# Carry order, paired state sums, packed-weight loads and fillers in a selective-scan block with a 4-bit FFN

**Profile.** The page is one execution under the profiler, slowest core; times in us unless marked ns, Lnnn a source line. Parts: engine busy times, 40 slices in busy tenths (PEclk is TensorE's granted clock), DMA queues, the critical chain, the costliest instruction groups (busy, mean ns, idle before and its releaser), DMA issues.

```text
span 319.5 us, 4895 instructions; the slowest of 8 cores (313.0 to 319.5 us)
## 1 busy us (share of the span) xinstructions
PE 279.7 (88%) x1639; PEld 191.7 (60%) x1639; DVE 259.3 (81%) x320; ACT 197.6 (62%) x409; POOL 204.2 (64%) x196
## 2 busy tenths in 40 slices
PE   6799988889795998998989789689996789999994
PEld 2377745434461755665656456366654679888993
DVE  3599997977988689999998999994959697797732
ACT  3486667776995668597699984646705344444421
POOL 2286761487769719959499698645103577977850
PEclk9999999987997799997997989979997699999999
DMA  6934403699000000000000000000057216345101
GB/s 101 272 96 129 147 25 91 145 286 362 4 0 0 2 1 1 2 0 2 0 2 2 0 2 0 0 2 0 27 139 204 81 52 185 96 127 159 52 0 66
DMA packets 12320, 22.87 MB, mean 72 GB/s; under 512 B 2413, under 2 KB 3925, under 8 KB 12168
## 3 DMA queue, kind: packets, MB, share of 16 engines
q1 hardware_dynamic: 12296, 22.57, 25.4%
HBM read 21.60 MB, written 0.96 MB: 71 GB/s over the span
## 4 chain that ended last, share of the span: by engine, by line
PE 34%; DVE 23%; ACT 15%; issue 11%; POOL 9%; DMA 5%; SPq 3%; DVEq 0%; POOLq 0%; ACTq 0%
PE bank L736 8%; ACT bank L1023 5%; POOL gain L1489 4%; PE bank L700 4%; PE bank L51 4%; PE bank L714 4%; PE bank L52 4%; PE bank L53 4%; DVE bank L1288 3%; DVE xc L1199 3%; DMA x_raw<-x 2%; DVE e_hist L1275 2%; DVE q L1389 2%; DVE prod L1298 2%; ACT bank L1010 1%
## 5 line engine op out<-in xcount | busy, mean ns | idle before, releaser
L1288 DVE TENSOR_TENSOR_SCAN bank<-bank,gain 128x1024 f32<-128x1024 f32 x32 | 73.3, 2292 | 9.8 <-ACT bank L1023 6.3
L1489 POOL TENSOR_TENSOR gain<-dtu_o,bb 128x1024 f32<-128x1024 f32 x32 | 75.2, 2357 | 6.7 <-DVE bank L1288 6.5
L736 PE MATMUL bank<-prod,ident 128*128 128x256 f32 x256 | 69.0, 417 | 2.0 <-DVE prod L1298 2.0
L736 PEld LDWEIGHTS bank<-prod,ident 128*128 128x128 f32 x256 | 50.9, 205 | 25.5 <-DVE prod L1298 10.0
L1023 ACT ACTIVATE bank<-dt,a_neg 128x255 f32<-128x255 f32 x128 | 53.0, 463 | 0.0
L1275 DVE TENSOR_TENSOR e_hist<-bank,dtu_t 128x1024 f32<-128x1024 f32 x32 | 38.8, 1214 | 11.7 <-ACT bank L1010 11.3
L700 PE MATMUL bank<-a_diag,tail_dt 32*128 32x512 f32 x128 | 36.4, 660 | 10.4 <-DVE e_hist L1275 10.2
L1010 ACT ACTIVATE bank<-bank 128x1024 f32<-128x1024 f32 x32 | 32.3, 1010 | 18.3 <-PE bank L700 18.3
L1298 DVE TENSOR_TENSOR prod<-bank,cc 128x1024 f32<-128x1024 f32 x32 | 38.9, 1214 | 0.6
L1537 POOL TENSOR_TENSOR wg_lo<-q,wg_hi 128x512 fp32r<-128x512 f32 (+1 forms) x14 | 17.0, 1225 | 23.6 <-ACT wg_hi L1120 23.5
L51 PE MATMUL bank<-xt_hi,wg_hi 128*128 128x256 f32 (+1 forms) x88 | 25.5, 290 | 1.5 <-DVE xt_lo L1409 1.5
(11 more groups left out here) (201 smaller groups left out, 601.3 us busy)
## 6 DMA issues: line engine op xcount, KB each, us to landing
wraw<-w_in SPq DMA_DIRECT2D x16, 256.0 KB, 4.5
q<-qw_gu SPq DMA_DIRECT2D x12, 256.0 KB, 3.7
bb<-bc_scratch SPq DMA_DIRECT2D x4, 512.0 KB, 8.4
cc<-bc_scratch SPq DMA_DIRECT2D x4, 512.0 KB, 13.0
wo<-w_out SPq DMA_DIRECT2D x1, 2048.0 KB, 18.9
q_late<-qw_gu SPq DMA_DIRECT2D x8, 256.0 KB, 3.8
q_late<-qw_d SPq DMA_DIRECT2D x6, 256.0 KB, 4.2
x_raw<-x SPq DMA_DIRECT2D x4, 256.0 KB, 7.2
```

The source lines that it names most:

```text
L736: last = pe.matmul(yp, ident[:, :], prod[:, s % RP, n, :], start=False, stop=(g4 == NG4 - 1 and n == 3))
L1288: dve.tensor_tensor_scan(state[s % 2], state[s % 2], gain[:, s % RG].rearrange("p n t -> p (n t)"), 0.0, ALU.mult, ALU.add).then_inc(h_don ...
L1489: pool.tensor_tensor(gain[:, s % RG], dtu_o[:, d % 2:d % 2 + 1, :].broadcast_to([P, 4, OWN]), bb[:, 4 * g4:4 * g4 + 4, :], ALU.mult).then_ ...
```

**Old kernel.**

| what | value |
|---|---|
| time, median of 3 runs | 322.44 us (321.06 to 324.08) |
| the profiled execution's own time | 321.66 us |
| its span, slowest core (core 1) | 319.5 us (cores: 313.0 to 319.5) |
| busy PE / DVE / ACT / POOL | 279.7 / 259.3 / 197.6 / 204.2 us |
| scan (L1288), 32 of 128x1024 | 73.3 us, 2292 ns each |
| product with C (L1298), weighting (L1275), 32 each | 38.9, 38.8 us, about 1214 ns each |
| gains on POOL (L1489), 32 | 75.2 us, 2357 ns each |
| identity sums on PE (L736) | 69.0 us; a slot's four take 1.89 us |
| softplus add on POOL (L355), 128x512 | 1265 ns each |
| granted TensorE clock, 60 to 80, 100 to 120, 240 to 250 us | 0.83, 0.83, 0.69 |
| granted TensorE clock, 244 to 252 us, in stretches of 2 us | 0.50 each; 252 to 254 us 0.51, then 1.00 |
| DMA, the first packed weights: issued, first unpacked | 234.5 us, 237.8 us |

**Reference program.**

```python
x = x + mamba(_layernorm(x))          # x: (4, 512, 512)
x = x + ffn(_layernorm(x))

# mamba: D_IN = 1024 channels, N = 16 states, K = 4 taps, R = 32
proj = h @ W_in.T;  x, gate = proj[..., :D_IN], proj[..., D_IN:]
x = silu(causal_conv(x, conv_w) + conv_b)
ts, Bm, Cm = split(x @ W_x.T), each through rms_forward
dt = softplus(ts @ W_dt.T + b_dt);  A = -exp(A_log)
state = state * exp(dt_t[..., None] * A) + (dt_t * u_t)[..., None] * B_t   # along the tokens
y = einsum('bdn,bn->bd', state, C_t) + x * D
return (y * silu(gate)) @ W_out.T

# ffn: 4-bit weights, W = scale[g_idx] * (nibble - (zero[g_idx] + 1))
inter = x @ w_gu;  gate, up = inter[..., :1376], inter[..., 1376:]
return (silu(gate) * up) @ w_d
```

**Modification.** SyncE issues the group indices before the convolution's weights, and the first four packed weights as soon as the last contraction is done. TensorE turns a tile's carry as before, but that of the last tile right behind its contraction; it computes the arguments of unit 10 and the gate of tile 4 at the start of slot 5; two filler matmuls ahead of the loop go, and twice two come ahead of the FFN. ScalarE copies the turned carries in another order around the decays. GpSimd adds the products of two state pairs in slots 28 to 30, so that TensorE sums two there and not four; it also takes the small index operations from VectorE and adds some carries a slot ahead. VectorE unpacks the zero points in two operations where it had eight, and unpacks three packed weights ahead of the last gate of y and the fourth behind it. The core of the diff:

```diff
--- before.py
+++ after.py
+    PAIRED = range(GROUPS - NG4, GROUPS - 1)
+    EARLY_EXP = CATCH_UP + 5
...
@@ SyncE
+                for s, rows_at in GROUP_PARTS:
+                    sp.dma_start(gi[s, :], g_idx[:, rows_at].rearrange("o (p c) -> (o p) c", c=IDX_C)).then_inc(
+                        index_in, 16)
...
+                sp.wait_ge(contracted, DT)
+                for i in range(RQ_FIRST):
+                    load_q(i)
                 sp.wait_ge(pad_zero, len(padded))
...
-                sp.wait_ge(contracted, DT)
-                for i in range(RQ_FIRST):
-                    load_q(i)
...
@@ TensorE
-                    pe.wait_ge(prod_done, s + 1)
+                    pe.wait_ge(*((paired, PAIRED.index(s) + 1) if s in PAIRED else (prod_done, s + 1)))
...
-                    for n in range(4):
+                    count = 2 if s in PAIRED else 4
+                    for n in range(count):
                         last = pe.matmul(yp, ident[:, :], prod[:, s % RP, n, :], start=False,
-                                         stop=(g4 == NG4 - 1 and n == 3))
+                                         stop=(g4 == NG4 - 1 and n == count - 1))
...
-                pe.wait_ge(tdtu_done, 2)
-                keep_busy(2)
                 for s in range(1, GROUPS + 1):
+                    if s == CATCH_UP:
+                        arguments(EARLY_EXP)
+                        gate(LATE_GATES)
                     for h in UNITS_AT.get(s, ()):
-                        arguments(h)
+                        if h != EARLY_EXP:
+                            arguments(h)
                     if 0 <= s - 1 < GROUPS:
                         sum_group(s - 1)
                     for d in at_slot(s, 1):
-                        if d:
+                        if 0 < d < DT - 1:
                             turn_carry(d)
                     if s == 2:
                         turn_gain(2)
...
                         if d >= 3:
                             turn_gain(d)
                     for d in at_slot(s, LEAD_DT - 1):
-                        if d in GATE_TILES:
+                        if d in GATE_TILES[1:]:
                             gate(d + 1)
                     for d in at_slot(s, 2):
                         if d:
                             contract(d, 0)
                             contract(d, 1)
+                            if d == DT - 1:
+                                turn_carry(d)
                     for d in at_slot(s, LEAD_DT):
                         dt_product(d)
                     for d in OUT_SLOTS.get(s, ()):
...
+
+                def keep_busy_ffn(n):
+
+                    for _ in range(n):
+                        pe.matmul(dp[0], ident[:, :], wo[:, 0, :], start=True, stop=True)
+
                 pe.wait_ge(x1_done, TM)
                 for i in range(3, 5):
                     pick(i)
+                keep_busy_ffn(2)
                 pe.wait_ge(member_done, 1)
                 for k in range(KH):
                     for t in range(TM):
...
                         last.then_inc(tp2_done, 1)
                 for i in range(5, UP):
                     pick(i)
+                keep_busy_ffn(2)
                 pe.wait_ge(hi2_done, KH)
                 pe.wait_ge(lo2_done, KH)
 
@@ ScalarE
                 exponentials(3)
                 copy_turned(1)
                 decays(0)
-                skip_diagonal(0)
                 exponentials(4)
                 copy_carry_t(0)
                 copy_carry(0)
+                skip_diagonal(0)
                 for s in range(GROUPS):
                     for h in UNITS_AT.get(s, ()):
-                        exponentials(h)
+                        if h != EARLY_EXP:
+                            exponentials(h)
                     for d in at_slot(s, 1):
-                        if d:
-                            copy_carry(d)
+                        if 0 < d < DT - 1:
+                            copy_carry_t(d)
                     if s < GROUPS - 1:
                         decays(s + 1)
+                    for d in at_slot(s, 1):
+                        if 0 < d < DT - 1:
+                            copy_carry(d)
+                    if s == CATCH_UP - 1:
+                        exponentials(EARLY_EXP)
                     if s == 0:
                         softplus_parts(2)
                     if s == 1:
...
                     for d in at_slot(s, LEAD_DT - 1):
                         if d >= 3:
                             softplus_logs(d)
-                        if d in GATE_TILES:
+                        if d in GATE_TILES[1:]:
                             gate_raw(d + 1)
+                    if s == CATCH_UP:
+                        gate_raw(LATE_GATES)
                     for d in at_slot(s, LEAD_TURN):
                         if d >= 3:
                             copy_turned(d)
...
                     for d in at_slot(s, 2):
                         if d:
                             skip_diagonal(d)
-                            copy_carry_t(d)
+                            if d == DT - 1:
+                                copy_carry_t(d)
+                                copy_carry(d)
                     for d in at_slot(s, LEAD_DT):
                         if d >= 3:
                             softplus_parts(d)
...
                                ACT.Copy).then_inc(member_done, 1)
                 norm_std(act, norm2)
                 act.preload_act_table_set(SILU_SET)
-                for i in range(2, 4):
-                    split_ffn(i)
                 for k in range(KH):
+                    if k % 2 == 0:
+                        split_ffn(2 + k // 2)
                     act.wait_ge(tp2_done, k // 2 + 1)
                     act.activation(x2_hi[:, k, :], tp2[k], ACT.Copy).then_inc(hi2_done, 1)
                 for i in range(4, UP):
@@ VectorE
-                    if m == 0:
-                        dve.wait_ge(index_in, 32)
...
-                        for j in range(QC):
-                            dve.tensor_scalar(zn[:, :].rearrange("g (c j) -> g c j", j=QC)[:, :, j], zw[:, :],
-                                              4 * j, 15, ALU.logical_shift_right,
-                                              ALU.bitwise_and).then_inc(nibble_done, 1)
+                        dve.wait_ge(pad_blank, 2)
+                        dve.tensor_tensor(zn[:, :].rearrange("g (c j) -> g c j", j=QC),
+                                          zw[:, :].unsqueeze(2).broadcast_to([QROWS, P // QC, QC]),
+                                          by_nibble[:, :].rearrange("g (c j) -> g c j", j=QC),
+                                          ALU.logical_shift_right).then_inc(nibble_done, 1)
                     if m == 5:
-                        dve.wait_ge(nibble_done, QC)
+                        dve.wait_ge(nibble_done, 1)
+                        dve.tensor_scalar(zn[:, :], zn[:, :], 15, None, ALU.bitwise_and).then_inc(nibble_done, 1)
+                        dve.wait_ge(nibble_done, 2)
...
                     if s % NG4 == 1 and s >= NG4 and not late_gate:
                         gate_y(s // NG4 - 1)
                     scan_group(s)
+                    mine = UNITS_AT.get(s, ())
+                    if late_gate:
+                        weighted(EARLY_EXP)
                     for d in at_slot(s, LEAD_TURN):
                         if d >= 3:
                             tail_sums(d)
-                    mine = UNITS_AT.get(s, ())
-                    for h in mine[:1]:
-                        weighted(h)
+                    if not late_gate:
+                        for h in mine[:1]:
+                            weighted(h)
                     if s == 2:
                         tail_sums(2)
                     read_group(s)
...
                     if down:
                         w = w.bitcast(F32)
                         dve.tensor_tensor(w, packed(i), z[0:kk, 0:nn], ALU.subtract).then_inc(sub_done, 1)
-                    if i + 1 < len(units):
+                    if KH - 1 <= i and i + 1 < len(units):
                         nibbles(i + 1)
                     if down:
                         dve.wait_ge(sub_done, sum(unit[0] for unit in units[:i + 1]))
                     dve.tensor_tensor(packed(i).bitcast(F32), w, s[0:kk, 0:nn], ALU.mult).then_inc(weight_done, 1)
 
                 dve.wait_ge(shift_done, 1)
-                nibbles(0)
+                for i in range(KH - 1):
+                    nibbles(i)
                 gate_y(DT - 1)
+                nibbles(KH - 1)
                 for i in range(2):
                     weight(i)
                 dve.wait_ge(xr_in, 16)
@@ GpSimd
+                pool.iota(by_nibble[:, :], pattern=[[0, P // QC], [4, QC]], base=0,
+                          channel_multiplier=0).then_inc(pad_blank, 1)
...
+                pool.wait_ge(index_in, 32)
+                for s, _ in parts:
```

(41 more changed lines are left out.)

**Predicted.** The prediction took VectorE's pace to bound the scan loop, with its waits removable. Savings of 2.0 + 4.5 + 0.8 + 2.2 + 0.5, 10 us off 322.4, gave 312.4; it predicted 312.5 us, range 307 to 319.

**Effect.** Faster: a run takes 0.93% less time than it did.

| | before | changed | ratio, 95% interval |
|---|---|---|---|
| time, median | 323.0 us (14 runs) | 319.66 us (14 runs) | 0.9907 (0.988 to 0.9934) |
| span of the profiled execution, slowest core | 319.5 us | 317.6 us | |
| mean span of the 8 cores | 316.1 us | 315.0 us | |

A forecast was written before the change was run, and what follows sets the result against it.

The forecast's parts named there:

- Slot 28: Scan loop: last carry turned right behind its contraction, so the decays start about 216.2; 1.8 to 2.2 us back.
- 4 to 5 us of VectorE's other loop waits: Scan loop: unit of slot 5 ahead, head fillers gone and carries reordered take 4 to 5 of 17 us of waits.
- the round through the argument bank: Scan loop: weighting, four passes and exponential through the one bank; claimed to be the rest of the waits, which stays.
- Clock: Only ahead of the FFN: granted 0.50 from 244 to 254 us, to be held by fillers; no loop term.
- Adding pairs of products on GpSimd in slots 28 to 30: Loop's end: pairing halves TensorE's 1.89 us sum of slot 30, behind a GpSimd add of about 1.3 us; 0.4 us.
- Packed weights sooner: Last gate: weights issued before the zero fills land long before 235, so the gate no longer waits; 0.4 us.
- 2 to 2.5 us ahead of the FFN by fillers: Ahead of the FFN: fillers cover TensorE's 1.82 and 1.49 us waits; transposes and first products 2 to 2.5 us sooner.
- 0.5 us in the first stage: First stage, where TensorE is full: moving index work off VectorE gives 0.5 us.
- strongest counter-case: Clock halves anyway, fillers cost double, carries and products collide in GpSimd and TensorE queues: 323 us; within 1% 0.11.

**Why the forecast of 3% was wrong.**

The cause of the small gain is one swap on ScalarE, inside the reordered carries from which the forecast expected time back. The change put the small copy of a tile's carry (0.18 us) behind the four decays (1.65 us) of the next slot. TensorE's next dt product (for the softplus of a later tile) waits for that copy, and the arguments for the next exponentials stand behind it in TensorE's queue. TensorE waited 5.7 us for it in the loop, VectorE's waits for exponentials rose from 6.9 to 13.3 us (mean of the cores, 75 to 215 us), and the loop from slot 4 to 24 took 109.7 us for 105.8. With only the small copy moved ahead of the decays the kernel took 313.89 us, ratio to the kernel before 0.9722 (0.9682 to 0.9762), where the changed kernel has 0.9907: 5.8 us between the medians.

That is near the 312.5 us of the forecast, but not for its reasons: in the traces the loop from slot 4 to 24 took 106.0 us even then, no less than before the change, while slots 24 to 28 gave 3.3 us.

Step by step:

- *Slot 28, 1.8 to 2.2 us back by turning the last carry right behind its contraction.* Right in mechanism and size: VectorE's 4.16 us wait for the decays of slot 28 became 2.23, and scan 24 to 28 fell from 20.5 to 18.4 us. It was not tried alone. With the small copy moved ahead of the decays the wait fell on, to 0.60 us, and the stretch to 17.2.
- *4 to 5 us of VectorE's other loop waits gone by a unit of exponentials taken ahead in slot 5, two filler matmuls out at the loop's head and the reordered carries.* This step failed. Scans 0 to 4 took 0.7 us less in the mean (22.0 to 21.3), but 21.3 is also what five of the eight cores had before, and the fillers were not tried alone. VectorE's 3.2 us wait for GpSimd's carries and 2.2 us for decays went, and 6.4 us came back as waits for exponentials. The forecast called the round through the argument bank (weighting, arguments, exponential) a fixed rest; in the timelines it had no slack, and what stood in front of the arguments in TensorE's queue lengthened it. The forecast read what ScalarE would wait for less, and not who waits for the copy that moved back. With the small copy ahead of the decays again the waits for decays returned (2.1 us), those for GpSimd's carries did not, and those for exponentials stayed at 8.1 us, above the 6.9 of before: VectorE idled 11.7 us in the loop where the kernel before had 12.3. So waits taken away at one place came back at another, and most of the 4 to 5 us was not there even without the swap. The unit taken ahead brought nothing: with it and a gate put back scans 4 to 8 took 0.5 us less, and the time, 318.37 us for 319.56, differs by less than the noise.
- *Clock.* Not in the sum of the loop at all. In the changed kernel TensorE spent 27.3 us of the 140 from 76 to 216 us at half clock (0.50 granted, 1.2 of 2.4 GHz), before 18.3, with the small copy moved ahead again 20.3. Around the scan of slot 16, a slot's sum took 3.48 us behind a stall of 0.99 us and 1.99 us where the stall was 0.27. The Trainium skill says in TensorE: Matmul & The Clock Gate, Part 1 (The HAM clock gate): "the default state is throttled, and activity releases the throttle". The changed kernel and the one with the swap undone agree with that in direction (TensorE idle 17.6 and 15.8 us from 75 to 215 us); the kernel before does not tell (idle 17.8 us, and the least time at half clock), so the sum of the waits alone does not account for the clock. How much of the 5.8 us is the wait itself and how much the clock was not separated.
- *Adding pairs of products on GpSimd in slots 28 to 30, worth 0.4 us.* The sign was right, the size was not: without the pairs the kernel took 2.0 us more (321.57 for 319.56), and the way from scan 28 to the last gate 20.0 us for 17.6. The forecast read TensorE's backlog off the old trace, in which VectorE's 4.16 us gap at slot 28 let TensorE catch up. With the gap halved and no pairs TensorE is full from there on (sum 1.73 and output product 1.72 us from start to start, against VectorE's 3.5 a slot), so that what the pairs take off it counts for 2.4 us, and without them the gain at slot 28 (2.1 us) is lost again at the last gate.
- *Packed weights sooner, 0.4 us.* Mis-sized: from the last gate to the layernorm 0.9 us were gained (6.3 to 5.4), as VectorE now shifts one packed weight between the gate and the residual add, where it shifted two and waited 0.7 us for the second (core 2). VectorE's waits for the load ahead of that gate (3.6 us) went too; what that gave lies in the 0.5 us from scan 28 to the last gate (18.1 to 17.6), together with the pairs. Loading and unpacking sooner were not tried apart.
- *2 to 2.5 us ahead of the FFN by fillers.* Mis-sized: 1.1 us came (5.7 to 5.0 and 69.4 to 69.0), and with the fillers out 319.26 us were measured, the same time. The clock held as forecast, but a faster TensorE came sooner to waits for others: with the fillers it waited 5.0 us from the layernorm to the end, 2.9 of them for weights that VectorE unpacks, and the first product came no sooner with them than without. The fillers also take TensorE's time, 1.88 us a pair.
- *0.5 us in the first stage.* 0.1 us came. VectorE's load from 20 to 40 us fell from 18.9 to 14.9 us (slowest cores), but TensorE bounds the stage (19.9 of those 20 us busy before), and it now also waited 2.0 us (mean) for GpSimd's split of the input weights. The indices landed late, and the index work moved to GpSimd stands ahead of the first split:

```profile
11.52 0.45 POOL L1487 CAST group<-gi 32x16 f32<-32x16 int32 x2 [8.80 <-DMA gi<-g_idx]
...
14.26 2.53 POOL L1461 TENSOR_TENSOR win_lo<-wraw,win_hi 128x512 fp32r<-128x512 f32 x2
...
22.55 0.50 PE L51 MATMUL bank<-xt_hi,win_hi 128*128 128x512 f32 x1 [1.14 <-POOL win_lo L1461]
```

This is the timeline of core 3 in the changed kernel: GpSimd waits 8.80 us for the indices, and its first split begins at 14.26 (11.43 on core 1 before). It was read from the traces and not tried.

The strongest counter-case, earlier carries and products colliding in the queues of GpSimd and TensorE, named the place but not the wait, and a change within 1% had a chance of 0.11; nothing in the rows had been followed from the moved copy to its readers.

**What to carry to other kernels.**

Before moving an instruction back in an engine's in-order queue, list who waits for its result and what stands behind those waiters; 0.18 us of work placed behind 1.65 us cost this kernel more than the waits it saved. Count a wait as gained only when the loop gets shorter by it: here 5.4 us of waits went and others took their place. A gap that goes on one engine may have been another's time to catch up: read again which queue is full without it, since here halving three sums was then worth 2.0 us and not 0.4. A faster clock is worth only what lies on TensorE's path: two pairs of fillers took away 5.5 us at half clock and changed the time by nothing that could be measured.

**What the runs showed of the hardware.**

In the loop of the changed kernel TensorE spent 27.3 us of 140 at half clock, though it was busy for 80 to 91% of every stretch of 20 us between 80 and 220 us (core 3). With one 0.18 us copy moved, which took five of its waits from 5.7 to 1.4 us in all, it was 20.3 us; the kernel before, with as much idle time as the changed one (17.8 and 17.6 us), had 18.3.

In one run, with both carry copies back, cores 2 and 3 were granted 0.81 from 214 us on to the end of their work, while cores 0 and 1 of the same die had 1.00. In the last 69 us this cost them 4.3 us.

In the tail and ahead of the FFN, with 1.88 us of filler in each of two waits, the granted clock stayed at 1.00 from 236 to 262 us on all cores; without them 5.5 us of it were at half clock, and before the change 9.3 us.
